# Two units per row-maximum call, and six PSUM banks divided four and two, in layer 0's attention

## The diff under test

Two units' maxima are now taken by one VectorE instruction that reads two adjacent PSUM banks. The maximum pass turns over four banks and signals once per pair; the exponents turn over two.

```diff
-                if m >= 3:
-                    pe.wait_ge(S["smax_done"], m - 2)
-                mm(bank(m % 3), QS0[b][0:PROD, h, tile(u % NT)], KS0[b][0:PROD, h, :],
+                if m >= 4 and m % 2 == 0:
+                    pe.wait_ge(S["smax_done"], m // 2 - 1)
+                mm(bank(m % 4), QS0[b][0:PROD, h, tile(u % NT)], KS0[b][0:PROD, h, :],
                    start=True, stop=True).then_inc(S["smax_ps"], 1)
...
-                pe.wait_ge(S["smax_done"], UN * (g + 1))
+                pe.wait_ge(S["smax_done"], UN // 2 * (g + 1))
...
-                if n >= 3:
-                    pe.wait_ge(S["exp_done"], n - 2)
-                mm(bank(3 + n % 3), KS0[b][0:KROWS, h, tile(kb)], QS0[b][0:KROWS, h, :],
+                if n >= 2:
+                    pe.wait_ge(S["exp_done"], n - 1)
+                mm(bank(4 + n % 2), KS0[b][0:KROWS, h, tile(kb)], QS0[b][0:KROWS, h, :],
                    start=True, stop=True).then_inc(S["st_ps"], 1)
...
             def s_max(m):
+                if m % 2 == 0:
+                    return
                 g, u = m // UN, m % UN
                 dve.wait_ge(S["smax_ps"], m + 1)
-                if u == 0 and g >= 2:
+                if u == 1 and g >= 2:
                     dve.wait_ge(S["negT_ps"], g - 1)
-                v.tensor_reduce(negm[:, g % 2, u:u + 1], bank(m % 3), AX.X, ALU.max, negate=True).then_inc(S["smax_done"], 1)
+                v.tensor_reduce(negm[:, g % 2, u - 1:u + 1], ps[:, m % 4 - 1:m % 4 + 1, :], AX.X, ALU.max,
+                                negate=True).then_inc(S["smax_done"], 1)
...
-                    f(PT[:, k % 2 * 4 + n % GH, :], bank(3 + n % 3), ACT.Exp, scale=MAPS).then_inc(S["exp_done"], 1)
+                    f(PT[:, k % 2 * 4 + n % GH, :], bank(4 + n % 2), ACT.Exp, scale=MAPS).then_inc(S["exp_done"], 1)
```

## The computation

```python
q, k, v = (to_heads(q), to_heads(k), to_heads(v))
...
q = q * cos + rotate_half(q) * sin
k = k * cos + rotate_half(k) * sin
attn = jnp.einsum('bhqd,bhkd->bhqk', q, k) / math.sqrt(hd)
attn = jax.nn.softmax(attn, axis=-1)
out = jnp.einsum('bhqk,bhkd->bhqd', attn, v)
```

## Where the time went without the edit

| what | before |
|---|---|
| time, median of 3 runs | 539.64 us (539.45 to 544.88) |
| span of the profiled execution | 542.7 us |
| TensorE matmuls busy | 442.5 us (82%) |
| VectorE busy | 349.2 us (64%) |
| ScalarE busy | 262.2 us (48%) |
| row maximum, 128 calls of 128x512 | 81.2 us busy, 681 ns mean |
| exponent, 128 calls of 128x512 | 70.0 us busy, 601 ns mean |
| maximum matmuls, 128 | 57.4 us busy, 456 ns mean |
| score matmuls, 128 | 50.3 us busy, 407 ns mean |
| value matmuls | 36.9 us busy, 651 ns mean |

### Its profile

One profiled execution on the slowest core, in us unless ns is written; L12 is line 12 of the kernel. 1 busy time (PEld: TensorE's weight loads), 2 busy tenths in 40 slices (PEclk: granted clock), 3 DMA queues, 4 the chain that ended last, 5 costly groups with the idle time before them and its releaser, 6 DMA issues.

```text
span 542.7 us, 7768 instructions
## 1 busy us (share of the span) xinstructions
PE 442.5 (82%) x2675; PEld 252.2 (46%) x2675; DVE 349.2 (64%) x770; ACT 262.2 (48%) x549; POOL 126.9 (23%) x137
## 2 busy tenths in 40 slices
PE   3679799998889988598768777788778897788896
PEld 1312223242225735444334566667657585673444
DVE  1988678878434546547747247867778668876652
ACT  1402567767775454156526445545545545543230
POOL 6101111111100000017213124534435423440000
PEclk9955889999999999897959889999999889988889
DMA  5485524000010006504750000000000000000000
GB/s 167 119 196 121 118 38 120 2 1 3 19 36 0 2 1 192 123 2 132 159 97 3 3 1 0 1 1 1 1 0 1 1 2 1 0 1 1 1 19 19
DMA packets 27380, 23.18 MB, mean 43 GB/s; under 512 B 13926, under 2 KB 25598, under 8 KB 26766
## 3 DMA queue, kind: packets, MB, share of 16 engines
q1 hardware_dynamic: 27342, 22.70, 17.1%
HBM read 17.23 MB, written 5.24 MB: 41 GB/s over the span
## 4 chain that ended last, share of the span: by engine, by line
PE 44%; DVE 15%; ACT 13%; issue 8%; DMA 6%; SPq 2%; POOL 0%; ACTq 0%; DVEq 0%
DVE late L1440 9%; PE ps L483 6%; DMA KS<-parts_layer 5%; PE ps L473 4%; PE ps L936 4%; ACT late L1753 3%; PE ps L453 3%; ACT late L1749 3%; PE ps L924 3%; PE ps L902 2%; PE ps L885 2%; PE ps L705 2%; PE ps L887 2%; ACT PT L1711 1%; PE ps L615 1%
## 5 line engine op out<-in xcount | busy, mean ns | idle before, releaser
L1440 DVE SCALAR_TENSOR_TENSOR late<-late 128x272 f32<-128x272 f32 x96 | 82.4, 894 | 38.3 <-ACT late L1753 38.2
L1890 POOL TENSOR_TENSOR late<-late 128x544 f32<-128x544 f32 x48 | 71.5, 1490 | 110.3 <-ACT late L1753 108.4
L1613 ACT ACTIVATE PT<-ps 128x512 f32<-128x512 f32 x128 | 70.0, 601 | 56.1 <-PE ps L473 55.8
L1047 DVE TENSOR_REDUCE negm<-ps 128x1 f32<-128x512 f32 x128 | 81.2, 681 | 22.4 <-PE ps L453 22.2
L936 PE MATMUL ps<-late 128*128 128x136 f32 x384 | 62.2, 297 | 29.1 <-DVE late L1440 28.8
L936 PEld LDWEIGHTS ps<-late 128*128 128x128 f32 x384 | 49.8, 191 | 45.1 <-DVE late L1440 44.9
L453 PE MATMUL ps<-KS,QS 72*128 72x512 bf16 x128 | 57.4, 456 | 8.6 <-DMA KS<-parts_layer 8.4
L924 PE MATMUL ps<-late 128*128 128x136 f32 x384 | 54.2, 299 | 1.9 <-ACT late L1739 1.9
L924 PEld LDWEIGHTS ps<-late 128*128 128x128 f32 x384 | 52.2, 208 | 4.4 <-issue 2.6
L473 PE MATMUL ps<-QS,KS 75*128 75x512 bf16 x128 | 50.3, 407 | 4.5 <-DMA QS<-negT 2.8
L1711 ACT ACTIVATE PT<-ps 128x512 f32<-128x512 f32 x32 | 19.5, 611 | 46.2 <-PE ps L840 46.2
(11 more groups left out here) (241 smaller groups left out, 676.8 us busy)
## 6 DMA issues: line engine op xcount, KB each, us to landing
QS<-parts_layer SPq DMA_DIRECT2D x6, 360.0 KB
KS<-parts_layer SPq DMA_DIRECT2D x6, 360.0 KB
parts_layer<-early SPq DMA_DIRECT2D x16, 128.0 KB, 2.8
parts_layer<-QS SPq DMA_DIRECT2D x8, 160.0 KB, 1.8
parts_layer<-early SPq DMA_DIRECT2D x8, 160.0 KB, 1.9
QS<-parts_layer SPq DMA_DIRECT2D x3, 384.0 KB
KS<-parts_layer SPq DMA_DIRECT2D x3, 384.0 KB
QS<-parts_layer SPq DMA_DIRECT2D x3, 288.0 KB
```

The source lines that it names most:

```text
L1047: v.tensor_reduce(negm[:, g % 2, u:u + 1], bank(m % 3), AX.X, ALU.max, negate=True).then_inc(S["smax_done"], 1)
L1440: v.scalar_tensor_tensor(out=two_heads(Db[:, s], k), in0=two_heads(W, k), scalar=7 * C2, in1=two_heads(W2[:, s], k), op0=ALU.mult, op1=ALU ...
L1613: f(PT[:, k % 2 * 4 + n % GH, :], bank(3 + n % 3), ACT.Exp, scale=MAPS).then_inc(S["exp_done"], 1)
L1890: g_.tensor_tensor(Fb[:, n % 2], Fb[:, n % 2], W2[:, n % 2], ALU.subtract).then_inc(S["f_ready"], 1)
```

## Forecast, written ahead of the run

TensorE was taken as the bound in the steady part of layer 0's attention, busy 12.13 of 12.30 us per group. Losses of 3.8 us in three full groups and 2.4 later sum to +6.2, giving 545.8 us, range 541.5 to 548.5.

## Timing with the edit

Run time went up by 1.7%.

| kernel | time, median | runs | ratio to the kernel before, 95% interval |
|---|---|---|---|
| before | 542.02 us | 4 | |
| changed | 549.49 us (547.50 to 554.91) | 4 | 1.0173 (1.0121 to 1.0226) |
| changed, once more, beside 538.46 us of before in new runs | 550.04 us (548.57 to 556.16) | 4 | 1.0249 (1.0137 to 1.0362) |

The change makes the kernel slower by about 2%. The median of before moved from 539.64 to 542.02 us with its fourth run, taken beside the changed kernel. The profiled execution of the changed kernel took 548.56 us, with a span of 546.8; that of before had a span of 542.7.

The account below looks back on a forecast made before the run.

Parts of the forecast that it names:

- Slower by over 1%: Outcome for the whole kernel's time, chance 0.60, against 0.34 for within 1% and 0.06 for faster by over 1%.
- The wait in the full groups: Layer 0's attention at clock 1.00: score matmuls wait for exponents, 0.25 us a block, 1.25 a group, 3.8 for three.
- The block in which ScalarE copies outT between two exponents: Once a group in layer 0's attention: fourth score waits until 82.97 instead of 82.24, values slip by about 0.5 us.
- the later groups: Layer 0's attention behind the three full groups, broken up by other work: an estimated loss of 2.4 us.
- The way to end not slower: Bank comes free in time; paired reductions take 5% off the 18 us in which the pipeline fills, giving 538.7 us.

## Review

### Why the prediction was right in direction and too small

**The main cause.** Slower by over 1% was the likeliest case forecast, and the time went up from 542.02 to 549.49 us (+1.7%). The cause is the third PSUM bank taken from the exponents. With the banks divided four and two and no pairing at all, the kernel took 547.20 us (1.0166, 1.0052 to 1.0279), against 538.46 for the kernel before on that chip. Between the output transposes of the first group and of the eighth the two traces of the changed kernel lost 10.3 and 10.7 us, of which 5.4 and 8.3 lie in the last 28 of the 128 units of scores, from unit 100 on. With three exponent banks there alone the changed kernel fell from 550.04 to 544.54 us, and with two banks there alone the kernel before rose from 538.46 to 548.35.

**The wait in the full groups: the mechanism as forecast, the size somewhat too large.** A block is the four score matmuls between two blocks of value matmuls. The forecast put its third score at 1.08 us after the first, the fourth at 1.57, and the values 0.25 us later than before. The trace has 1.08, 1.57 and 0.26. The block in which ScalarE copies outT between two exponents was to lose 0.5 and lost 0.54 (values to values 3.04 before, 3.58 after), but the next block, with the output transposes, gave back 0.12 (3.60 and 3.48). A group cost 0.96 us, not 1.25, and three of them 2.9, not 3.8. The Trainium skill, page "Perfetto Trace Analysis", section "Matmuls", advises rotating independent matmul groups through different PSUM banks, so that one's evacuation overlaps the next one's matmuls. This case's trace agrees, and shows that the number of banks decides: 12.30 us a group on three, 13.26 on two.

**The step that failed: the later groups.** What lies behind the three full groups was put at a loss of 2.4 us, an estimate given without its working, and no term allowed for a change of TensorE's clock there. It lost 7.4 us: from the output transposes of the fifth group to those of the eighth the changed kernel took 43.5 us and the kernel before 36.1, while the stretch between these and the full groups lost nothing. Of the 7.4 us, 5.4 were lost from unit 100 on, where the maximum matmuls have ended (29.63 us against 24.26). There the granted clock was 1.00 in all three traces with three exponent banks (the kernel before, the same with extra matmuls, and the changed kernel with the third bank given back) and 0.69 to 0.89 in all five with two (the changed kernel twice, the same with extra matmuls, the same division without pairing, and the kernel before with a bank taken away there). The other 2.0 us lie before unit 100, where the changed kernel had 6.9 us at the lower level, 1.2 GHz, and the kernel before 3.3. That early spell was absent, some 3.4 or some 6.8 us long in traces with either number of banks, so this part is not shown to come from the change.

**How much of it is the clock.** From unit 100 on the wait can be seen at full clock: from one block of values to the next the changed kernel took 3.04 us where the kernel before took 2.68, then 3.71 where it took 3.38, and at the very end 2.55 where it took 2.55. That is 0 to 0.4 us a block, near the 0.25 forecast for a block of a full group. With the clock at its lower level a block took 4.96 us where it took 2.55. In the whole late stretch the lower level held for 17.4 us, against 3.3 before. If all work took twice as long at it, half of that time would be lost; this is the most that the clock can have cost, as an estimate 8.7 us against 1.7, and taking it off leaves 34.8 us against 34.4. So the clock can hold nearly all of the 7.4 us. The exact share is not shown: the last piece of one run, all of it at the lower level, took 12.2 us against 7.8 at full clock, which is less than double.

**What stays open: why the clock falls.** That two banks bring the low clock from unit 100 on is shown; by which feature of the work is not. The busy share does not tell the traces apart: in one of the changed kernel TensorE was busy for 7.36 of 8.60 us ahead of the fall, and the kernel before held full clock at 11.25 of 13.40. With 26 extra matmuls in the gaps the changed kernel still fell, after 9.30 busy us of 9.95, and took 43.5 us as without them. The Trainium skill, page "TensorE: Matmul & The Clock Gate", section "A second HAM failure mode: psum-queue depth-cycling", tells of a kernel that cycles through PSUM banks, in which small idle gaps between groups of matmuls let the clock swing between its two levels. The traces agree in part: from unit 100 on the ring of two banks falls and that of three does not, but filling the gaps did not hold the clock.

**The range.** 541.5 to 548.5 us did not hold 549.49. With the 7.4 us measured in place of 2.4, and 2.9 in place of 3.8, the sum is +10.3, which from 539.64 gives 549.9. That this meets 549.49 so closely is in part luck: from the 542.02 us that the kernel before took with its fourth run it would be 552.3, and the part behind the attention, which the change does not touch, took 374.1 us in the changed kernel's trace against 379.1.

**The way to end not slower** had the bank come free in time and the reductions gain. The bank did not come free in time, as the third score above shows. The reductions did become cheaper, 77.0 us busy instead of 81.2, but VectorE was not the bound in a full group: on the same division of the banks, pairing changed it from 13.38 to 13.26 us.

### What to carry to other kernels

Before taking a bank from a ring, add up what holds one: from a score matmul's start to its exponent's 0.43 us, the exponent 0.60, and 0.05 to the next matmul, 1.08 in all, against a score every 0.44; two banks cover 0.88 and three cover 1.32. Then look for the stretch where the ring's partner work has ended: there the ring of two ran at the lower clock for 7 to 20 us in five traces, and a block of values took 4.96 us and not 2.55, where the wait alone cost 0 to 0.4. Where a bank lies idle late in a stage, give it back to the ring that waits, as three banks in the last 28 units returned 5.5 us here.

### What the runs showed of the hardware that was not expected

The granted clock fell to its lower level behind a stretch in which TensorE was busy for 86%, and in another kernel behind one with 93%, while kernels with three exponent banks held the full clock at 84%. One reduction over two banks took 1.18 us back to back (two in 2.36), against 1.24 for two single ones (four in 2.48). The rows, after and before:

```profile
101.62 2.36 DVE L1049 TENSOR_REDUCE negm<-ps 128x2 f32<-128x1024 f32 x2 [0.24 <-PE ps L453]
...
103.35 2.48 DVE L1047 TENSOR_REDUCE negm<-ps 128x1 f32<-128x512 f32 x4 [0.35 <-PE ps L453]
```

Joining two calls saves 5%, the size that the way to end faster had counted on, and no more.
